# The late tiles' table behind each pair's rows, and the values' second half between attended values and scores

**Profile.** One profiled execution on the slowest core, in us unless ns is written; L12 is line 12 of the kernel. 1 busy time (PEld: TensorE's weight loads), 2 busy tenths in 40 slices (PEclk: granted clock), 3 DMA queues, 4 the chain that ended last, 5 costly groups with the idle time before them and its releaser, 6 DMA issues.

```text
span 408.6 us, 14485 instructions
## 1 busy us (share of the span) xinstructions
PE 381.0 (93%) x6028; PEld 322.0 (79%) x6028; DVE 269.5 (66%) x721; ACT 242.5 (59%) x516; POOL 237.7 (58%) x241
## 2 busy tenths in 40 slices
PE   8989999989999899899999999999999898799990
PEld 4757888878888788688888888888898787488870
DVE  3576667758776767586678758875888688444540
ACT  5737666666666566656765666566575755245440
POOL 4324316855685578467856484746443737775773
PEclk9999999999999999999999999999999999999996
DMA  8920001021202110211021010104612411365310
GB/s 263 318 71 27 29 29 53 2 81 39 68 3 79 55 54 2 80 55 55 2 80 55 27 30 2 54 3 135 218 56 63 125 29 65 104 166 156 92 46 7
DMA packets 23760, 29.41 MB, mean 72 GB/s; under 512 B 2780, under 2 KB 17758, under 8 KB 23568
## 3 DMA queue, kind: packets, MB, share of 16 engines
q1 hardware_dynamic: 20384, 21.67, 17.4%
q0 software_dynamic: 2784, 6.55, 4.6%
q10 hardware_dynamic: 528, 0.26, 0.2%
HBM read 18.63 MB, written 10.11 MB: 70 GB/s over the span
## 4 chain that ended last, share of the span: by engine, by line
PE 84%; DVE 6%; issue 3%; ACT 3%; DMA 1%; POOL 1%; POOLq 0%; SPq 0%
PE bank L654 22%; PE bank L721 14%; PE bank L662 11%; PE bank L708 8%; PE bank L672 8%; PE bank L687 7%; PE bank L911 6%; PE bank L892 3%; PE bank L902 2%; PE bank L740 1%; DMA ctxT<-ctx_t 1%; PE bank L878 1%; ACT soft L1027 1%; PE bank L642 1%; POOL out L613 1%
## 5 line engine op out<-in xcount | busy, mean ns | idle before, releaser
L524 POOL TENSOR_TENSOR soft<-soft,inv 128x1024 f32<-128x1024 f32 (+1 forms) x32 | 60.5, 1892 | 90.2 <-DVE inv L1220 90.2
L1018 ACT COPY qk<-bank 128x512 f32<-128x512 f32 x104 | 60.4, 583 | 33.2 <-PE bank L654 30.6
L721 PEld LDWEIGHTS bank<-wo_sb,attended 128*128 128x128 f32 x512 | 66.6, 191 | 5.9 <-issue 0.7
L1036 ACT COPY attended<-bank 128x512 f32<-128x512 f32 x64 | 34.4, 589 | 56.9 <-PE bank L708 56.9
L721 PE MATMUL bank<-wo_sb,attended 128*128 128x128 f32 x512 | 67.5, 275 | 0.6 <-issue 0.6
L1213 DVE TENSOR_REDUCE top<-bank 128x8 f32<-128x512 f32 x64 | 43.9, 686 | 31.1 <-PE bank L672 31.1
L662 PE MATMUL bank<-rounded 128*128 128x512 f32 x192 | 60.6, 424 | 0.9 <-ACT values L1022 0.8
L654 PE MATMUL bank<-rounded,parts 128*128 128x512 f32 x192 | 57.9, 415 | 1.6 <-ACT qk L1018 1.2
L654 PE MATMUL bank<-x_hi,parts 128*128 128x512 f32 x128 | 53.7, 428 | 0.2 <-ACT qk L1018 0.2
L1219 DVE TENSOR_REDUCE total<-soft 128x16 f32<-128x1024 f32 x32 | 38.9, 1216 | 18.2 <-ACT soft L1027 18.1
L613 POOL DMA_INDIRECT out<-qk x39 | 38.4, 984 | 14.4 <-issue 8.8
(11 more groups left out here) (163 smaller groups left out, 653.6 us busy)
## 6 DMA issues: line engine op xcount, KB each, us to landing
qk<-sorted_rows SPq DMA_DIRECT2D x39, 130.0 KB, 2.1
ctxT<-ctx_t SPq DMA_DIRECT2D x8, 256.0 KB, 3.2
upw<-up_w SPq DMA_DIRECT2D x1, 2048.0 KB, 12.6
up_high<-fxT SPq DMA_DIRECT2D x8, 256.0 KB, 3.9
parts<-up_high SPq DMA_DIRECT2D x1, 2048.0 KB, 9.0
xin<-x SPq DMA_DIRECT2D x7, 256.0 KB, 2.9
xres<-x SPq DMA_DIRECT2D x7, 256.0 KB, 2.9
sorted_rows<-pad_row SPq DMA_DIRECT2D x1, 1170.0 KB, 7.5
```

The lines of the kernel that those rows point to most:

```text
L524: nc.gpsimd.tensor_tensor(rows_of, rows_of, inv[:, b2, 0:n].unsqueeze(2).to_broadcast([P, n, SEQ]), ALU.mult).then_inc(normed, 1)
L721: last = mm(Y_BANK[:, 0:D], attended[:, b2, j, :], wo_sb[:, j, :], start=(j == 0), stop=(j == PAIRS - 1), skip_group_check=True)
L1018: copy(qk[:, par, u, :], bank[:]).then_inc(unit_act_out, 1)
```

**Old kernel.**

| what | value |
|---|---|
| median of 3 runs | 408.81 us (407.05 to 409.8) |
| profiled execution, its own time | 410.41 us |
| its span | 408.6 us |
| TensorE matmuls busy | 381.0 us (93%) |
| VectorE busy | 269.5 us (66%) |
| ScalarE busy | 242.5 us (59%) |
| GpSimd busy | 237.7 us (58%) |
| chain that ended last, TensorE's share | 84% |
| mean granted TensorE clock | 0.991 of full speed |

**Computes.**

```python
x = x + attention(layernorm(x), ctx)        # 16 heads of 64, all 64 keys of the same sequence
h = layernorm(x)
xn = rms_norm(h, scale)
ids = argmin(dist2(xn, centroids))          # one of 8 experts for each token
for e in range(8):
    a, g = split(xn @ up_w[e])              # 128 -> 2 x 256
    y = (a * silu(g)) @ down_w[e]           # 256 -> 128
    out = where(ids == e, y, out)
x = x + (out + h)
```

**Patch.** In an attention step, TensorE's second half of the values now comes behind the attended values and ahead of the next scores; the wait for the turned probabilities moves to the last matmul of the projection. In the feed-forward part, the work on the second table moves behind the low part of each pair's rows (and one pair later in part), the rows' addresses and the experts' numbers are written by separate steps, and SyncE waits for the addresses alone. Each number that TensorE loads now holds the two experts of one pair (it held four), and is kept in registers until the pair's down projection. Ahead of the first late tiles, eight filler matmuls go, and the down projection and the turning of earlier pairs take their place.

```diff
 # TensorE, attention step
                     next_unit(3)
                     if valued:
-                        project(s - 2, t % 2, 1)
+                        project(s - 2, t % 2, 1, lambda: attend_waits(s - 1))
+                    elif s > 0:
+                        attend_waits(s - 1)
...
-                    next_values(1, lambda: after_waits(s, g, t, has_prev))
+
                     if follows:
                         attend(s - 1, (t + 3) % TPG, (t + 1) % 2)
+                    next_values(1, lambda: after_waits(s, g, t, has_prev))
...
 # TensorE, feed-forward pairs
             def experts(q):
-
-                four = pe.value_load(t_experts[0:1, q:q + 1], min_val=0, max_val=EXPERTS ** 4 - 1)
-                return [(four // EXPERTS ** n) % EXPERTS for n in range(4)]
+                two = pe.value_load(t_experts[0:1, q:q + 1], min_val=0, max_val=EXPERTS ** 2 - 1)
+                return [two % EXPERTS, two // EXPERTS]
...
             for q in range(3, FPAIRS + 2):
 
-                if q == EARLY // 2:
-
-                    stay_awake(8, T_BANK)
+                late = q == EARLY // 2
+                if late:
+                    down(q - 2, e[q - 2])
+                    turn_act(q - 1)
                     pe.wait_ge(tiles_found, 4)
                 if q < FPAIRS:
                     turn_rows(q)
+                    e.append(experts(q))
...
-                e = experts(q)
-                down(q - 2, e)
+                if not late:
+                    down(q - 2, e[q - 2])
...
-                if q <= FPAIRS:
+                if q <= FPAIRS and not late:
                     turn_act(q - 1)
...
                 if q < FPAIRS:
-                    up(q, e)
+                    up(q, e[q])
 # SyncE, ahead of the late rows' loads
-            sp.wait_ge(tiles_found, 4)
+            sp.wait_ge(tiles_found, 3)
 # VectorE, feed-forward pairs
             for q in range(3, FPAIRS + 2):
+                late = q == EARLY // 2
+                if late:
+                    results(q - 2)
                 if 3 < q < FPAIRS:
                     rows_rest(q)
-                results(q - 2)
+                if not late:
+                    results(q - 2)
...
+                if q == 6:
+                    tiles_upto(of_each, 1, used[:])
+                    late_strides(of_each)
                 if q == 7:
+                    spread_tiles(LATE, late_row)
                     name_tiles(EARLY, LATE)
                 if q < FPAIRS:
                     gated_acts(q)
-                if q == 5:
-                    tiles_upto(of_each, 1, used[:])
-                    late_strides(of_each)
-                if q == 6:
-                    spread_tiles(LATE, late_row)
+                if q == 7:
+                    name_experts(EARLY, LATE)
```

More of the change, by code:

```diff
@@ L175, in xattn_ffn @@
         tile_r = sb("tile_r", [P, LATE])
-        pair_e = sb("pair_e", [P, FPAIRS + 4])
-        t_experts = sb("t_experts", [P, FPAIRS + 2], I32)
+        t_experts = sb("t_experts", [P, FPAIRS], I32)
         t_row = sb("t_row", [P, 2 * FPAIRS], I32)
@@ L631, in _, with stay_awake @@
             mm = nc.tensor.matmul
-            def stay_awake(n, bank):
+            def stay_awake(n):
                 for _ in range(n):
-                    mm(bank[:, :], ones_b[:], ones_b[:].unsqueeze(1).to_broadcast([P, 4, P]), start=True,
+                    mm(KV_BANK[0][:, :], ones_b[:], ones_b[:].unsqueeze(1).to_broadcast([P, 4, P]), start=True,
                        stop=True)
@@ L767, in _ @@
             pe.wait_ge(awake_made, 1)
-            stay_awake(14, KV_BANK[0])
+            stay_awake(14)
             pe.wait_ge(c_hi_out, 1)
@@ L796, in after_waits @@
             def after_waits(s, g, t, has_prev=False):
-                if s > 0:
-                    attend_waits(s - 1)
                 scores_waits(s + 1, g + (t + 1) // TPG, (t + 1) % TPG)
@@ L911, in up, with last_waits @@
                         last = mm(UP_BANK[n][:, :], a[:, n * P:(n + 1) * P],
-                                  b[:, bass.ds(e[2 + n] * (2 * HID), 2 * HID)], start=(m == 0), stop=(m == 2))
+                                  b[:, bass.ds(e[n] * (2 * HID), 2 * HID)], start=(m == 0), stop=(m == 2))
                     last.then_inc(up_ready, 1)
             groups(group)
+            def last_waits(s, t):
+                attend_waits(s - 1)
+                after_waits(s, last, t)
             last = GROUPS - 1
@@ L939, in _ @@
                     context_values(t + 1, par, 1)
-                    project(s - 2, b2, 1, lambda: after_waits(s, last, t))
+                    project(s - 2, b2, 1, lambda: last_waits(s, t))
                 else:
@@ L952, in _ @@
             pe.wait_ge(pt_out, 2 * s)
-            up(0, experts(0))
+            e = [experts(0)]
+            up(0, e[0])
             turn_rows(1)
@@ L961, in _ @@
             attend(s, TPG - 1, 1)
-            up(1, experts(1))
+            e.append(experts(1))
+            up(1, e[1])
             turn_rows(2)
@@ L966, in _ @@
             turn_normed(last - 1, 1 - par, T_BANK)
-            e = experts(2)
-            down(0, e)
+            e.append(experts(2))
+            down(0, e[0])
             turn_act(1)
             dots(last - 1, T_BANK)
-            up(2, e)
+            up(2, e[2])
             for q in range(3, FPAIRS + 2):
-                if q == EARLY // 2:
-                    stay_awake(8, T_BANK)
+                late = q == EARLY // 2
+                if late:
+                    down(q - 2, e[q - 2])
+                    turn_act(q - 1)
                     pe.wait_ge(tiles_found, 4)
@@ L1170, in _ @@
             for q in range(3, FPAIRS + 1):
+                late = q == EARLY // 2
+                if late:
+                    act_turned(q - 1)
                 if q < FPAIRS:
@@ L1178, in _ @@
                     take_ranks(last, T_BANK)
-                act_turned(q - 1)
+                if not late:
+                    act_turned(q - 1)
                 if q == 3:
@@ L1350, in group @@
                     if t == 0 and g == GROUPS - 2:
-                        seq.mark(v.memset(ahead[:], 0.0))
-                        seq.then(v.memset(pair_e[:], 0.0))
+                        seq.then(v.memset(ahead[:], 0.0))
             def take_counts(bank):
@@ L1394, in name_tiles, with name_experts @@
             def name_tiles(first, n):
-                a, b = first // 2, (first + n) // 2
-                c = b if n < LATE else FPAIRS + 2
-                pairs = tile_e[:, 0:n].rearrange("p (j n) -> p j n", n=2)
                 v.tensor_scalar(t_row[:, first:first + n], tile_r[:, 0:n], float(EXPERTS * REGION), None,
                                 ALU.min).then_inc(tiles_found, 1)
[L1401 to L1405, removed]
+            def name_experts(first, n):
+                a, b = first // 2, (first + n) // 2
+                pairs = tile_e[:, 0:n].rearrange("p (j n) -> p j n", n=2)
+                v.scalar_tensor_tensor(out=t_experts[:, a:b], in0=pairs[:, :, 1], scalar=float(EXPERTS),
+                                       in1=pairs[:, :, 0], op0=ALU.mult, op1=ALU.add).then_inc(tiles_found, 1)
             def use_tiles(n):
@@ L1454, in _ @@
             name_tiles(0, EARLY)
+            name_experts(0, EARLY)
             gather_x2(last - 1, 1 - par, range(TPG - 1))
```

**Predicted.** The prediction took the time as a sum along TensorE, busy 93% of the span: 408.8 + 2.7 (switches) - 2.3 (stops) - 3.0 (tail) = 406.2 us, 80% range 402.5 to 410.5 us.

**After the run.** The edit cost 1.6% of the run time.

The changed kernel takes 414.38 us (median of 10 runs, 413.61 to 415.23); the kernel before took 407.62 us in the same rounds (10 runs, 405.4 to 411.91). The ratio is 1.0161, with a 95% interval of 1.0135 to 1.0186: the change costs 6.6 us by the ratio (the two medians lie 6.8 us apart). The profiled execution took 415.11 us, with a span of 413.4 us. The profiled execution of before (410.41 us) was one of its longer ones, so that the two spans lie only 4.8 us apart.

What follows compares the result with a forecast made beforehand.

Steps and rivals of the forecast that it cites:

- the 3 us that the prediction took off for the tail: Tail: second-table work moved behind each pair's rows hides under up matmuls, table about 2 us earlier; net minus 3 us.
- The price of a switch: Attention: going from large to small matmuls twice in a step costs 0.1 us for each of 27 steps, plus 2.7 us.
- slack on ScalarE and VectorE: Attention step: TensorE runs almost without a gap, so slack on ScalarE or VectorE is worth little; no size given.
- three stops ahead of the scores: Attention: TensorE stops, 4.6 us in total, taken for late instructions; half expected to go, minus 2.3 us.
- The strongest way to slower: Whole kernel: seams 0.25 us each, no stop goes, clock falls for 2 us: 414.6 us; slower by over 1% given 0.10.

**Why the prediction was wrong.**

The prediction was 406.2 us, a little faster; measured were 414.38 us against 407.62 us. The main cause is the price of switching TensorE between matmuls on its full 128*128 array and matmuls on 64*64 tiles. The old order ran attended values and scores, both on 64*64 tiles, one behind the other. The new order puts full-array matmuls between them and so makes two more switches in each step. With the attention order changed alone, the kernel took 414.42 us, the whole loss. A second term failed beside it: the 3 us that the prediction took off for the tail never came.

**The price of a switch was mis-sized.** The prediction put 0.1 us on a step, and 2.7 us on 27 steps. The runs showed 0.30 us a step, 8.1 us in all (measured free of stops, with the wait of the next point taken out). That alone would have made the sum 411.6 us. The prediction took its price from one place only: how much longer the values last when small matmuls follow (0.92 against 0.78 us). The seam has other parts that the old order could not show, as it had neither edge. The projection, now ahead of the attended values, went from 0.81 to 0.98 us, the attended values from 0.98 to 1.09 us, and the scores from 1.04 to 1.09 us. Steps grew by 0.22 to 0.36 us from the switches; the first step of a group, 0.69 us longer, holds the wait of the next point as well. Together that is 9.3 us over attention, free of stops. A single matmul of 8 columns, put between attended values and scores of the old kernel, lengthened each step by 0.26 to 0.28 us, though a tiny matmul among full-array ones costs 0.03 us. So neither the large matmuls' own work nor the moved waits are needed for the longer steps. That kernel took 414.35 us; that it met the change's time so closely is partly chance, as it kept one stop that cost its profiled run 5.5 us.

The Trainium skill, "TensorEngine Tiling (Array Packing)", Tiling Modes, says that changing the tiling mode drains TensorE. These traces agree in so far as the price falls on the rows at the switches (0.98 to 1.09 us for the attended values).

**A wait was not foreseen.** The prediction called slack on ScalarE and VectorE worth little. In the first step of five groups, TensorE waits 0.2 us for a bank: the values' second half lands later against the next scores, VectorE's copy and the places behind it run into the next softmax, and ScalarE frees a bank late. In the first step of the last group it waits 0.6 us until VectorE is done with the places. With the places put ahead of that copy both waits were gone and the kernel took 413.27 us. That is 1.1 us less by the medians, of different rounds, and 1.9 us less by the two traces: between one sixth and three tenths of the loss.

**The stops went, by more than was put down, and why is open.** The prediction took three stops ahead of the scores, 4.6 us in all, for instructions that came late, and expected half to go, 2.3 us. All of them went, up to the last group. In the profiled execution of before, five steps ran over by 6.3 us; in two other traces with the old order it was 3.4 and 3.7 us. The change saved that, and without it the loss would be larger. The trace of before shows the loads of weights run dry inside a burst (TensorE's weight loads, before):

```profile
85.03 0.89 PEld L672 LDWEIGHTS bank<-qk 64*64 64x64 f32 x51
87.63 0.31 PEld L672 LDWEIGHTS bank<-qk 64*64 64x64 f32 x13 [1.70 <-issue]
```

A packet passed the DMA queue for instructions between 85.25 and 85.50 us, just ahead of the stop, while other transfers kept the DMA engines 79% busy (84 to 86 us). In the run with the tiny matmul the one stop that was left, 2.4 us, stood in a stretch with the DMA engines 82% busy (284 to 288 us). That the instructions came late, behind other transfers, fits both, and is argued, not shown: the changed kernel ran from 284 to 288 us with the DMA engines 77% busy and did not stop. The two attention orders have the same instructions in number ahead of each scores, so it is not their count that decides. Why one order stops and the other doesn't stays open, all the more as the old kernel with a tiny matmul between the bursts kept one stop. The Trainium skill, "Runtime: NRT & Kernel Launch", Instruction fetch mechanics, says that the sequencer fetches 256 instructions at a time and that this is mostly hidden; attended values and scores are 256 instructions in 2.0 us here, and if the stops are fetches, they are not hidden at that pace.

**The gain in the tail never reached the end.** The prediction took 3 us off for work on the second table that hides behind TensorE's matmuls. TensorE's part came true at first: its late up matmuls started 2.3 us earlier, counted from the last places (the moment at which VectorE writes the last addresses for the scatter). A fallen clock took half of it back, and its last matmuls started 1.0 us earlier. But the end is set by GpSimd, which issues 39 stores at 1.29 us each, begins with them behind its last scatter, and pauses once for the first 16 to land (2.84 us before, 3.59 us after). With the feed-forward part changed alone, the last store started 57.3 us behind the last places, against 57.2 us before, and the time was 408.11 us against 407.72 us. The chain of waits of before led through TensorE up to 393 us of 408.6 us, and hid this: the two engines run nearly level, and it followed one of them. With eight fillers more in the tail, TensorE's last matmuls came 2.7 us later and the last store 1.7 us later, so TensorE had 1.0 us to spare.

**The strongest way to slower**, at 414.6 us, hit the number by luck, as its errors cancel. Its 0.25 us for the seams was about right (0.30 measured). But it had the stops stay, and they went. It kept the 3 us of gain in the tail, which never came. And it charged 2 us for a falling clock. The clock did fall, to 0.73 of full speed from 360 to 370 us, behind waits of 1.96, 0.91 and 1.17 us. The first late pair's up matmuls held TensorE for 2.7 us (361.01 to 363.73), where those of the pair ahead, at the full clock, held it for 1.5 us. Yet with the attention order changed alone the clock stayed up in the tail and the time was the same (414.42 against 414.38 us), as the stores hide it.

By the runs: 9.3 us for switches and the wait, less the 3.4 to 6.3 us of stops, gives 3.0 to 5.9 us up to the last group; the first step of the last group is dearer by 0.5 to 0.7 us, nearly all of it the wait for the places (7.03 us, against 6.51, 6.30 and 6.29 us with the old order and 6.34 us with the places first), and the tail adds 0 to 0.9 us. The 6.6 us measured lie within that.

**What to carry to other kernels.**

Keep matmuls on the same tile size of the array together: a switch pair costs more than the step into it shows, so price it by inserting one tiny matmul of the other size. Before counting a gain in a tail, take the engine that issues the stores and ask whether it ever waits for the results; here it didn't, and the gain stopped there. And read step lengths in a repeated loop one by one, since a few stops hide in a total and vary from run to run.

**What the runs showed of the hardware that was not expected.**

One bf16 matmul of 8 columns between two bursts on 64*64 tiles costs 0.27 us in all, of which its own distance to the next start is 0.11 us; a tiny one among full-array matmuls takes 0.03 us. In three traces of the old attention order the first stop came in the same step and was 1.9 us long; the second also had its step, but took 1.6, 1.4 and 1.1 us; and a third, of 2.0 us, was there in one trace only. The old order's runs spread over 6.5 us, and the new order's over 1.6 us. After one stop of 2.4 us in the middle of steady work the granted clock went to 1.2 GHz, half of its 2.4 GHz, for 6.8 us (286.7 to 293.5), though TensorE worked without a gap from 287.1 us on: a matmul of 512 columns came every 0.43 us, where it is 0.23 us.
